# Recommendation tower: eleven instead of twelve tables as one-hot products, thirty gathers released by other gates

## The chip, the cores and the metric

The kernel runs on all 8 cores of one Trainium2 chip. Each core takes 256 of the 2048 samples and works alone; the tables and weights are the same for all. The metric is the device time in microseconds of the slowest core, the median of several runs.

## The reference

For each sample 26 embedding rows of 128 numbers are looked up. With the sample's own "bottom" row they make 27 vectors. The 351 products between two different ones and the bottom row (479 numbers) go through three layers:

```
e = jnp.stack([tbl_0[ids[:, 0]], ..., tbl_25[ids[:, 25]]], axis=1)      # (2048, 26, 128)
all_emb = jnp.concatenate([r_bottom_output[:, None, :], e], axis=1)
gram = jnp.einsum('bfd,bgd->bfg', all_emb, all_emb)
z = gram[:, _TRIU_I, _TRIU_J]                                           # 351 products
h = jnp.concatenate([z, r_bottom_output], axis=1)
h = jnp.maximum(h @ W_top1 + b_top1, 0.0)                               # 479 -> 512
h = jnp.maximum(h @ W_top2 + b_top2, 0.0)                               # 512 -> 256
y = h @ W_top3                                                          # 256 -> 1
```

All is float32. The tables have 1000, 1250, 12500 or 125000 rows.

## The kernel before

**Two ways of looking up.** Twelve small tables (ONEHOT: ten of 1000 rows, then tables 1 and 3 of 1250) are loaded whole and multiplied by one-hot matrices on TensorE (PE). The other fourteen are gathered row by row with indirect DMAs that GpSimd (POOL) issues. Both ways end in XT, which holds for each of the 256 samples 27 columns of 128 numbers.

**One-hot products.** Tables are taken in pairs, the units 0 to 5. For each chunk k of a table (8 chunks for 1000 rows, 10 for 1250; VK) VectorE (DVE) makes a one-hot tile (L515) for both tables of the unit. PE multiplies (L340): the first two tables directly in float32, the others as two products, with table_hi, which ScalarE (ACT) makes (L628), and table_lo, which VectorE makes (L504). SyncE loads the tables in order; unit 5 reuses the space of earlier tables and waits for 4 used tables. Behind it SyncE issues the loads of the weights w1 and w2. ScalarE moves a unit's result to XT (L631). The semaphore table_used counts the tables that PE is done with.

**Gathers.** Each gather fetches 128 rows (64 KB); one per column of `rows`, 28 in all, numbered q. GROUPS puts them in twelve groups, six for each of two batch tiles of 128 samples: two groups of one gather (the last two tables, from `alone`), then four groups of three (32 samples of the twelve tables in `joined`). POOL issues them in order. Before some it waits for a gate: TABLES_BEFORE[q] tables used, SETS_BEFORE[q] sets of products done (gram_full), or BLOCKS_BEFORE[q] blocks of layer 1 done (h1_full). PE transposes a group once it has landed (transpose_rows, L358), and move_rows copies it to XT. The first eight groups stand after units, by ROWS_AFTER: the group with gathers 8, 9, 10 after unit 3 (the fourth unit), the one with 11, 12, 13 after unit 4.

**Gram products.** Four samples at a time are multiplied with themselves (L381). gram_products(v), v = 0 to 16, are sets of 16 samples (the last two of 8); the first 8 are tile 0. ScalarE and VectorE copy each set from PSUM (take_blocks). For a tile, make_pairs (VectorE) turns the blocks, make_packs copies them into dense columns, and PE transposes those (turn_high L404, turn_low L410).

**Layers.** bottom_of_layer_1 (L394) multiplies the bottom rows with their part of w1. layer_1 (L419, L425), layer_2 (L436) and layer_3 (L450) follow. bottom_of_layer_1(1) writes to the bank from which y of tile 0 is copied, so it waits for that copy (y_made).

The order of PE's work is written out by hand. Engines run their queues in order, and each waits on semaphores.

Of the kernel before, what the change touches and what calls it, by code (L numbers as in the profile page):

```python
# [16 lines left out]
TILE = 128  # L17
# [3 lines left out]

ONEHOT = [6, 7, 8, 9, 10, 12, 16, 21, 22, 25, 1, 3]
NO = len(ONEHOT)
VK = [-(-SIZES[t] // 256) * 2 for t in ONEHOT]
MAX_K = max(VK)
# [35 lines left out]
NG = sum(g[1] for g in GROUPS)  # L63


AFTER_TURN = [10, 11]


ROWS_AFTER = {0: [0, 1], 1: [2], 2: [3], 3: [4], 4: [5], 5: [6, 7]}

TABLES_BEFORE = {4: 1, 5: 1, 6: 2, 7: 2, **{q: q - 5 for q in range(8, 18)}}
SETS_BEFORE = {18: 1, 19: 3, 20: 5, 21: 7, 22: 9, 23: 10, 24: 11}
BLOCKS_BEFORE = {25: 1, 26: 3, 27: 4}


PACKS = [(1, 4), (5, 4)] + [(g, 3) for g in range(9, F, 3)]
# [4 lines left out]
NC = len(CHUNK_ROWS)  # L83
# [8 lines left out]
GW = F - 1  # L92

WARM_UP = 3

GE = "sem-ge"

# [20 lines left out]
def build():  # L118
# [23 lines left out]
    with ctx:  # L142
# [79 lines left out]
        h1_full = sem("h1_full")  # L222
# [72 lines left out]
        @block.gpsimd  # L295
        def _(pool):
            nc.gpsimd.memset(XT[:, :, F:], 0.0).then_inc(padding_set, 1)
            pool.wait_ge(index_ready, 16)
            for n, (gather, size, _, _, feature, _) in enumerate(GROUPS):
                if n == NGT - JOINED:  # L300
                    pool.wait_ge(index_made, 1)
                for q in range(gather, gather + size):
                    if q in TABLES_BEFORE:
                        pool.wait_ge(table_used, TABLES_BEFORE[q])
                    if q in SETS_BEFORE:
                        pool.wait_ge(gram_full, SETS_BEFORE[q])
                    if q in BLOCKS_BEFORE:
                        pool.wait_ge(h1_full, BLOCKS_BEFORE[q])
                    if feature >= JOINED:
                        source, row = alone[feature - JOINED], index[:, 0, q:q + 1]  # L310
                    else:
                        source, row = joined, row_index[:, q:q + 1]
                    nc.gpsimd.indirect_dma_start(rows[:, q, :], None, source,  # L313
                                                 bass.IndirectOffsetOnAxis(ap=row, axis=0)).then_inc(rows_ready[n], 16)

        @block.tensor
        def _(pe):
# [29 lines left out]
            def transpose_rows(n):  # L347
                gather, size, *_ = GROUPS[n]
                if n == 0:
                    pe.wait_ge(ident_ready, 16)  # L350
                if n >= 2:

                    pe.wait_ge(rows_moved[n % 2], n // 2)
                if n in AFTER_TURN:

                    pe.wait_ge(pairs_moved[n % 2], 1)
                for i in range(size):
                    last = nc.tensor.transpose(ps_rows[n % 2][:, i * 128:(i + 1) * 128],  # L358
                                               rows[:, gather + i, :], ident[:, :])
                    if i == 0:  # L360
                        last.wait_op(rows_ready[n], size * 16, GE)
                last.then_inc(rows_full[n % 2], 1)
# [44 lines left out]
            def turn_low(t):  # L407
                pe.wait_ge(packs_made[1], (t + 1) * (len(PACKS) - HIGH))
                for c in range(NC - 1):
                    last = nc.tensor.transpose(ps_low[:, c * TILE:(c + 1) * TILE], packed[:, c * 128:(c + 1) * 128], ident[:, :])  # L410
                    if c == 0:
                        last.wait_op(packs_made[0], t + 1, GE)
                last.then_inc(low_full, 1)
# [32 lines left out]
            def layer_3(t):  # L446
# [4 lines left out]
                                            stop=(c == C2 - 1)).wait_op(h2_made[c % 2], t + 1, GE)  # L451
                last.then_inc(y_full, 1)

            pe.wait_ge(zeros_set, 1)
            for _ in range(WARM_UP):
                nc.tensor.matmul(ps_rows[0][:, 0:TILE], h2[:, 0, 0, :], h2[:, 0, 0, :], start=True, stop=True)
# [3 lines left out]
            for u in range(NU):  # L460
# [2 lines left out]
                    spread_ids(u + IDS)  # L463
                for n in ROWS_AFTER.get(u, []):
                    transpose_rows(n)
            for v in range(6):
                gram_products(v)
            transpose_rows(8)
            for v in range(6, 10):
                gram_products(v)  # L470
            transpose_rows(9)
            bottom_of_layer_1(0)
            gram_products(10)
            gram_products(11)
            turn_high(0)
            turn_low(0)
            layer_1(0)
            transpose_rows(10)
            layer_2(0)
            gram_products(12)  # L480
            transpose_rows(11)
            gram_products(13)
            layer_3(0)
            bottom_of_layer_1(1)
            for v in range(14, 17):
                gram_products(v)
            turn_high(1)
            turn_low(1)
            layer_1(1)
# [4 lines left out]
        def _(dve):  # L494
# [25 lines left out]
            def move_rows(n):  # L520
                nc.vector.tensor_copy(*rows_views(n)).wait_op(rows_full[n % 2], n // 2 + 1, GE).then_inc(rows_moved[n % 2], 1)
# [66 lines left out]
            take_blocks(8)  # L588
            make_packs(0)
            take_blocks(9)  # L590
            move_rows(9)
            take_blocks(10)
            take_blocks(11)
            move_pairs(0)
            layer_1(0)
            layer_2(0)
            take_blocks(12)
            move_rows(11)
            take_blocks(13)
            layer_3(0)  # L600
            for v in range(14, 17):
# [9 lines left out]
        def _(act):  # L611
# [70 lines left out]
            for u in range(NU):  # L682
# [9 lines left out]
                        bottom_ready, 16, GE).then_inc(bottom_moved, 1)  # L692
                for n in ROWS_AFTER.get(u, []):
                    move_rows(n)
            for v in range(6):
                take_blocks(v)
            move_rows(8)
            for v in range(6, 9):
                take_blocks(v)
            make_packs(0)  # L700
# [1 line left out]
                take_blocks(v)  # L702
            move_pairs(0)
            layer_1(0)
            move_rows(10)
            layer_2(0)
            for v in range(12, 17):
                take_blocks(v)
# [75 lines left out]
```

## Time and profile before

| | |
|---|---|
| median of 3 runs | 90.41 us (89.9 to 91.0) |
| the profiled execution | 90.82 us |
| span of its slowest core (core 4) | 89.3 us |
| spans of the eight cores | 84.1 to 89.3 us |
| PE busy | 71.6 us (80%) |
| DVE / ACT / POOL busy | 49.5 / 42.2 / 32.6 us |
| moved by DMA on this core | 10.32 MB |

Times are counted from the first instruction of the core. PE is the TensorE matmul queue, DVE VectorE, ACT ScalarE, POOL GpSimd, SP SyncE. A float32 matmul stands as two records. The granted clock of TensorE is 1.00 at 2.4 GHz and 0.50 at 1.2 GHz. In a timeline row the bracket holds the idle time of the engine before the row and what ended it.

### The profile page before, as it was taken

What the parts mean: (1) busy time and instruction counts of PE and PEld (TensorE: products, weight loads), DVE (VectorE), ACT (ScalarE), POOL (GpSimd) and SP (SyncE); (2) the same over time, 40 slices, a digit from 0 to 9 for tenths busy, and PEclk for the clock granted to TensorE, in tenths of its full rate; (3) what the DMA queues carried; (4) which work ended last, traced back from release to release, by engine and by line L of the source; (5) the groups of instructions that cost most, each with busy time, mean ns of one, the idle gap of its engine ahead of it and who ended that gap; (6) DMA issues with size and microseconds to landing.
All of it is one profiled execution on the core that took longest, in us unless ns stands there. A gap on an engine that the chain in (4) does not pass through costs nothing.

```text
span 89.3 us, 1410 instructions; the slowest of 8 cores (84.1 to 89.3 us)
## 1 busy us (share of the span) xinstructions
PE 71.6 (80%) x478; PEld 64.8 (73%) x478; DVE 49.5 (55%) x119; ACT 42.2 (47%) x87; POOL 32.6 (37%) x33
## 2 busy tenths in 40 slices
PE   3395999999999904999994999885699487639981
PEld 3244778699899804999993999875599367529970
DVE  0439974499999999542000566883721452673111
ACT  2440136698988963303406578581615420650130
POOL 6187103868744580015444444461417300000000
PEclk9999999999999995559999999999999999997599
DMA  0499999999579998101100111101011200000000
GB/s 18 50 296 330 297 276 294 345 334 323 151 241 247 264 340 340 42 0 28 39 9 20 29 29 42 42 26 44 0 29 33 59 0 0 0 0 7 0 0 0
DMA packets 3511, 10.32 MB, mean 116 GB/s; under 512 B 1000, under 2 KB 1257, under 8 KB 3376
## 3 DMA queue, kind: packets, MB, share of 16 engines
q1 hardware_dynamic: 2594, 8.36, 29.8%
q0 software_dynamic: 896, 1.84, 7.8%
q8 instruction: 4, 0.07, 0.3%
q10 hardware_dynamic: 14, 0.04, 0.2%
q14 instruction: 3, 0.02, 0.1%
HBM read 10.23 MB, written 0.00 MB: 115 GB/s over the span
## 4 chain that ended last, share of the span: by engine, by line
PE 57%; DMA 20%; DVE 7%; ACT 7%; issue 5%; POOL 1%; SPq 0%; POOLq 0%; DVEq 0%
PE ps_onehot L340 29%; DMA rows<-joined,row_index 13%; PE ps_gram L381 12%; DMA stage<-small 7%; PE ps_rows L358 3%; PE ps_h L425 3%; DVE pairs L540 2%; PE ps_onehot L425 2%; ACT gram L642 2%; PE ps_h L436 2%; ACT gram L641 2%; ACT XT L634 1%; PE ps_h L419 1%; DVE gram L529 1%; POOL rows L313 1%
## 5 line engine op out<-in xcount | busy, mean ns | idle before, releaser
L313 POOL DMA_INDIRECT rows<-joined,row_index x24 | 26.4, 1101 | 27.1 <-PE ps_onehot L340 12.3
L340 PE MATMUL ps_onehot<-onehot,table_hi 128*128 128x256 f32 x84 | 22.9, 307 | 0.0
L340 PE MATMUL ps_onehot<-onehot,table_lo 128*128 128x256 f32 x84 | 22.3, 300 | 0.0
L515 DVE TENSOR_SCALAR onehot<-ids_rel 128x512 fp32r<-128x512 f32 x50 | 17.8, 425 | 2.8 <-ACT ids_rel L621 1.6
L381 PE MATMUL ps_gram<-XT 128*128 128x104 f32 x128 | 16.1, 276 | 2.9 <-ACT XT L634 1.3
L381 PEld LDWEIGHTS ps_gram<-XT 128*128 128x128 f32 x128 | 15.1, 191 | 3.8 <-issue 3.6
L340 PEld LDWEIGHTS ps_onehot<-onehot,table_hi 128*128 128x128 f32 x84 | 17.8, 211 | 0.0
L340 PEld LDWEIGHTS ps_onehot<-onehot,table_lo 128*128 128x128 f32 x84 | 17.7, 211 | 0.0
L628 ACT CAST table_hi<-stage 128x1024 fp32r<-128x1024 f32 (+1 forms) x10 | 11.0, 1096 | 9.2 <-DMA stage<-small 8.2
L504 DVE TENSOR_TENSOR table_lo<-stage,table_hi 128x1024 fp32r<-128x1024 f32 (+1 forms) x10 | 12.5, 1268 | 3.9 <-PE ps_onehot L340 2.2
L528 DVE COPY gram<-ps_gram 32x104 f32<-32x104 f32 (+1 forms) x17 | 5.3, 313 | 16.1 <-PE ps_gram L381 15.9
L641 ACT COPY gram<-ps_gram 32x104 f32<-32x104 f32 (+1 forms) x17 | 5.4, 316 | 11.7 <-PE ps_gram L381 10.3
L340 PE MATMUL ps_onehot<-onehot,stage 128*128 128x256 f32 x32 | 9.8, 479 | 1.3 <-DMA stage<-small 1.3
L631 ACT COPY XT<-ps_onehot 128x512 f32<-128x512 f32 x6 | 6.5, 1085 | 8.4 <-PE ps_onehot L340 8.4
L340 PEld LDWEIGHTS ps_onehot<-onehot,stage 128*128 128x128 f32 x32 | 7.8, 249 | 3.5 <-DVE onehot L515 1.9
L358 PE MATMUL ps_rows<-ident,rows 128*128 128x128 f32 x28 | 5.3, 298 | 5.4 <-DMA rows<-joined,row_index 5.4
L313 POOL DMA_INDIRECT rows<-alone,index x4 | 4.6, 1155 | 9.5 <-PE ps_onehot L340 7.4
L358 PEld LDWEIGHTS ps_rows<-ident,rows 128*128 128x128 f32 x28 | 3.3, 149 | 6.5 <-DMA rows<-joined,row_index 6.2
L634 ACT COPY XT<-ps_rows 128x384 f32<-128x384 f32 (+1 forms) x10 | 6.7, 713 | 1.4 <-PE ps_rows L358 1.4
L529 DVE COPY gram<-ps_gram 32x104 f32<-32x104 f32 (+1 forms) x17 | 5.4, 318 | 0.2
L642 ACT COPY gram<-ps_gram 32x104 f32<-32x104 f32 (+1 forms) x17 | 5.4, 318 | 0.2
L436 PE MATMUL ps_h<-h,w_sb 128*128 128x128 f32 x32 | 4.0, 279 | 0.0
(51 smaller groups left out, 57.2 us busy)
## 6 DMA issues: line engine op xcount, KB each, us to landing
stage<-small SPq DMA_DIRECT2D x10, 512.0 KB, 11.3
stage<-small SPq DMA_DIRECT2D x2, 640.0 KB, 8.1
w_sb<-w SPq DMA_DIRECT2D x1, 1024.0 KB, 12.5
w_sb<-w SPq DMA_DIRECT2D x1, 512.0 KB, 12.2
rows<-joined,row_index POOLq DMA_INDIRECT x24, 4.0
bottom<-bottom_t SPq DMA_DIRECT2D x1, 128.0 KB, 14.7
ident<-identity SPq DMA_DIRECT2D x1, 64.0 KB, 10.1
rows<-alone,index POOLq DMA_INDIRECT x4, 5.1
```

The costliest lines, as they stand in the source:

```text
L313: nc.gpsimd.indirect_dma_start(rows[:, q, :], None, source, bass.IndirectOffsetOnAxis(ap=row, axis=0)).then_inc(rows_ready[n], 16)
L340: last = nc.tensor.matmul(ps_onehot[u % 2][:, i * B:(i + 1) * B], part[:, k * D:(k + 1) * D], onehot[:, column_at(u, k) % RING, i, :].bitc ...
L358: last = nc.tensor.transpose(ps_rows[n % 2][:, i * 128:(i + 1) * 128], rows[:, gather + i, :], ident[:, :])
L381: last = nc.tensor.matmul(ps_gram[v % 2][:, i * S * GW:(i + 1) * S * GW], four.rearrange("p s f -> p (s f)"), four[:, :, 1:F], start=True, ...
L504: nc.vector.tensor_tensor(*lo_views(n), ALU.subtract).wait_op(hi_made, n - DIRECT + 1, GE).then_inc(lo_made, 1)
L515: columns_of_k = nc.vector.tensor_scalar(onehot[:, number % RING, 0:size, :], ids_rel[:, u % IDS, 0:size, :], float(k), None, ALU.is_equal)
L529: nc.vector.tensor_copy(*blocks[1]).then_inc(gram_moved[v % 2], 1)
L628: nc.scalar.copy(table_hi[:, n % HIS, 0:VK[n] * D], staged(n)).wait_op(table_ready[n], 16, GE).then_inc(hi_made, 1)
L631: nc.scalar.copy(*onehot_views(u)).wait_op(table_used, last_of(u), GE).then_inc(onehot_moved, 1)
L634: nc.scalar.copy(*rows_views(n)).wait_op(rows_full[n % 2], n // 2 + 1, GE).then_inc(rows_moved[n % 2], 1)
L641: nc.scalar.copy(*blocks[0]).wait_op(gram_full, v + 1, GE)
L642: nc.scalar.copy(*blocks[1]).then_inc(gram_moved[v % 2], 1)
```

## The change

Table 3 is no longer a one-hot table: eleven are left, the last unit has one table, and fifteen tables are gathered, three of them from `alone`. There are 30 gathers in 14 groups, seven for each tile. The gates are other ones. Tables: gather q from 10 on waits for q - 7 tables where it waited for q - 5 (from 8 on). Sets: gathers 19 to 29. The gate on h1_full is gone. ROWS_AFTER and PE's order are adapted: group 9 (one gather) is transposed after gram_products(1); after unit 3 PE transposes the group with gathers 9, 10, 11, after unit 4 the one with 12, 13, 14. bottom_of_layer_1(0) moves from before gram_products(10) to behind turn_low(0), bottom_of_layer_1(1) from before gram_products(14) to behind gram_products(16). keep_warm is new: four products whose result nobody reads, into a bank that is free by then.

```
-ONEHOT = [6, 7, 8, 9, 10, 12, 16, 21, 22, 25, 1, 3]
+ONEHOT = [6, 7, 8, 9, 10, 12, 16, 21, 22, 25, 1]
...
-AFTER_TURN = [10, 11]
-ROWS_AFTER = {0: [0, 1], 1: [2], 2: [3], 3: [4], 4: [5], 5: [6, 7]}
-TABLES_BEFORE = {4: 1, 5: 1, 6: 2, 7: 2, **{q: q - 5 for q in range(8, 18)}}
-SETS_BEFORE = {18: 1, 19: 3, 20: 5, 21: 7, 22: 9, 23: 10, 24: 11}
-BLOCKS_BEFORE = {25: 1, 26: 3, 27: 4}
+AFTER_TURN = [12, 13]
+ROWS_AFTER = {0: [0, 1], 1: [2, 3], 2: [4], 3: [5], 4: [6], 5: [7, 8]}
+TABLES_BEFORE = {5: 1, 6: 1, 7: 1, 8: 2, 9: 2, **{q: q - 7 for q in range(10, 19)}}
+SETS_BEFORE = {19: 1, 20: 2, 21: 4, 22: 5, 23: 7, 24: 8, 25: 9, 26: 10, 27: 11, 28: 11, 29: 11}
...
-                    if q in BLOCKS_BEFORE:
-                        pool.wait_ge(h1_full, BLOCKS_BEFORE[q])
...
+            def keep_warm():
+
+                pe.wait_ge(gram_moved[1], 2 * (len(GRAM_SETS) // 2))
+                for _ in range(KEEP_WARM):
+                    nc.tensor.matmul(ps_gram[1][:, 0:TILE], w1_sb[:, NC, 0:TILE], bottom[:, 0:TILE], start=True, stop=True)
...
-            for v in range(6):
+            gram_products(0)
+            gram_products(1)
+            transpose_rows(9)
+            for v in range(2, 6):
                 gram_products(v)
-            transpose_rows(8)
+            transpose_rows(10)
             for v in range(6, 10):
                 gram_products(v)
-            transpose_rows(9)
-            bottom_of_layer_1(0)
+            transpose_rows(11)
             gram_products(10)
             gram_products(11)
             turn_high(0)
             turn_low(0)
+            bottom_of_layer_1(0)
             layer_1(0)
-            transpose_rows(10)
+            transpose_rows(12)
             layer_2(0)
             gram_products(12)
-            transpose_rows(11)
+            transpose_rows(13)
             gram_products(13)
             layer_3(0)
-            bottom_of_layer_1(1)
             for v in range(14, 17):
                 gram_products(v)
+            bottom_of_layer_1(1)
+            keep_warm()
             turn_high(1)
             turn_low(1)
             layer_1(1)
...
-            for v in range(6):
+            take_blocks(0)
+            take_blocks(1)
+            move_rows(9)
+            for v in range(2, 6):
                 take_blocks(v)
-            move_rows(8)
+            move_rows(10)
```

The last piece is ScalarE's queue; the other move_rows of both engines only take the new group numbers.

On POOL the gathers stand as follows before, from the first one on (each row with the semaphore that it waits for):

```order
L313 DMA rows<-alone,index 128x128 [waits index_ready]
L313 DMA rows<-alone,index 128x128
L313 DMA rows<-joined,row_index 128x128 [waits index_made]
L313 DMA rows<-joined,row_index 128x128
L313 DMA rows<-joined,row_index 128x128 [waits table_used] x10
L313 DMA rows<-alone,index 128x128 [waits table_used] x2
L313 DMA rows<-joined,row_index 128x128 [waits table_used] x2
L313 DMA rows<-joined,row_index 128x128 [waits gram_full] x7
L313 DMA rows<-joined,row_index 128x128 [waits h1_full] x3
```

And in the changed kernel, where the same line is L310:

```order
L310 DMA rows<-alone,index 128x128 [waits index_ready]
L310 DMA rows<-alone,index 128x128 x2
L310 DMA rows<-joined,row_index 128x128 [waits index_made]
L310 DMA rows<-joined,row_index 128x128
L310 DMA rows<-joined,row_index 128x128 [waits table_used] x10
L310 DMA rows<-alone,index 128x128 [waits table_used] x3
L310 DMA rows<-joined,row_index 128x128 [waits table_used]
L310 DMA rows<-joined,row_index 128x128 [waits gram_full] x11
```

Five gathers go out without a gate instead of four, and the last eleven wait for sets alone.

On PE the second tile before, from gram_products(12) to turn_low(1):

```order
L381 MATMUL ps_gram<-XT 128x104 x4
L358 MATMUL ps_rows<-ident,rows 128x128 x3
L381 MATMUL ps_gram<-XT 128x104 x4
L450 MATMUL ps_onehot<-h,cols 1x128 x2
L394 MATMUL ps_h_0<-bottom,w_sb 128x128
L394 MATMUL ps_h_1<-bottom,w_sb 128x128
L394 MATMUL ps_onehot<-bottom,w_sb 128x128 x2
L381 MATMUL ps_gram<-XT 128x104 x8
L404 MATMUL ps_rows<-ident,packed 125x128
L410 MATMUL ps_rows<-ident,packed 128x128 x2
```

The same stretch in the changed kernel (L378 is L381 before, L355 is L358, L447 is L450, L391 is L394, L401 and L407 the turns):

```order
L378 MATMUL ps_gram<-XT 128x104 x4
L355 MATMUL ps_rows<-ident,rows 128x128 x3
L378 MATMUL ps_gram<-XT 128x104 x4
L447 MATMUL ps_onehot<-h,cols 1x128 x2
L378 MATMUL ps_gram<-XT 128x104 x8
L391 MATMUL ps_h_0<-bottom,w_sb 128x128
L391 MATMUL ps_h_1<-bottom,w_sb 128x128
L391 MATMUL ps_onehot<-bottom,w_sb 128x128 x2
L455 MATMUL ps_gram<-bottom,w_sb 128x128 x4
L401 MATMUL ps_rows<-ident,packed 125x128
L407 MATMUL ps_rows<-ident,packed 128x128 x2
```

The four products with the bottom rows now follow the last gram products, and the four of keep_warm (L455) stand between them and the turn.

In the first tile PE's stretch from gram_products(6) to the start of layer_1(0) reads in the changed kernel:

```order
L378 MATMUL ps_gram<-XT 128x104 x16
L355 MATMUL ps_rows<-ident,rows 128x128 x3
L378 MATMUL ps_gram<-XT 128x104 x8
L401 MATMUL ps_rows<-ident,packed 125x128
L407 MATMUL ps_rows<-ident,packed 128x128 x2
L391 MATMUL ps_h_0<-bottom,w_sb 128x128
L391 MATMUL ps_h_1<-bottom,w_sb 128x128
L391 MATMUL ps_onehot<-bottom,w_sb 128x128 x2
L416 MATMUL ps_h_0<-pairs_t,w_sb 128x128
```

The rows of L391 stood between the three transposes (L355) and the eight products behind them (L378) before.

## Rows read from the trace of the kernel before

**Rows 1.** The list of cores: span and mean granted clock.

```profile
core 4: 89.3 us, clock 0.943
```

**Rows 2.** The page, busy time (share of the span) and instructions, core 4.

```profile
PE 71.6 (80%) x478; PEld 64.8 (73%) x478; DVE 49.5 (55%) x119; ACT 42.2 (47%) x87; POOL 32.6 (37%) x33
```

**Rows 3.** PE's timeline (start, us, what, idle before), cores 4, 1, 0: after unit 3.

```profile
34.73 0.90 PE L358 MATMUL ps_rows<-ident,rows 128*128 128x128 f32 x3 [3.64 <-DMA rows<-joined,row_index]
...
32.44 0.55 PE L358 MATMUL ps_rows<-ident,rows 128*128 128x128 f32 x3 [3.11 <-DMA rows<-joined,row_index]
...
33.00 0.90 PE L358 MATMUL ps_rows<-ident,rows 128*128 128x128 f32 x3 [2.83 <-DMA rows<-joined,row_index]
```

**Rows 4.** The chain that ended last, core 4: start us, us, what.

```profile
18.33 3.83 PE ps_onehot L340 x32
...
25.79 8.90 DMA rows<-joined,row_index
...
34.73 0.90 PE ps_rows L358 x3
35.64 5.97 PE ps_onehot L340 x32
41.61 0.33 PE ps_rows L358 x3
41.94 4.81 PE ps_onehot L340 x40
...
46.77 1.01 ACT XT L631
...
69.12 2.55 DMA rows<-joined,row_index
```

**Rows 5.** Windows, core 4: length, busy by engine, then PEclk, DMA share, GB/s.

```profile
25.00:30.00 5.00, 5.00 (x45) 5.00 (x44) 5.00 (x11) 4.41 (x7) 2.10 (x3) 1.00 0.96 269
30.00:35.00 5.00, 1.36 (x11) 1.16 (x10) 5.00 (x11) 3.61 (x4) 3.04 (x2) 0.86 0.93 330
35.00:40.00 5.00, 5.00 (x25) 5.00 (x25) 2.84 (x4) 0.87 (x1) 0.18 (x1) 0.50 0.14 53
...
82.00:84.00 2.00, 2.00 (x11) 2.00 (x11) 0.40 (x2) 0.37 (x1) 0.00 (x0) 0.50 0.00 0
```

**Rows 6.** The page's clock line in 40 slices, core 0, then core 1.

```profile
PEclk9999999999999995699999999999999999985899
...
PEclk9999999999999999999999999999999999985899
```

**Rows 7.** PE's timeline, core 4: the waits of the middle and the end.

```profile
61.19 2.00 PE L381 MATMUL ps_gram<-XT 128*128 128x104 f32 x16 [0.96 <-DVE XT L521]
...
64.23 0.71 PE L419 MATMUL ps_h<-pairs_t,w_sb 125*128 125x128 f32 x4 [0.69 <-ACT pairs_t L660]
...
71.72 0.55 PE L358 MATMUL ps_rows<-ident,rows 128*128 128x128 f32 x3 [1.55 <-DMA rows<-joined,row_index]
...
74.29 0.68 PE L394 MATMUL ps_h<-bottom,w_sb 128*128 128x128 f32 x4 [0.63 <-DVE y L577]
...
79.53 0.37 PE L404 MATMUL ps_rows<-ident,packed 128*125 128x128 f32 x1 [1.73 <-ACT packed L650]
```

**Rows 8.** POOL's timeline, core 4: gathers 9, 10 and 24.

```profile
23.25 1.08 POOL L313 DMA_INDIRECT rows<-joined,row_index  x1 [0.30 <-issue]
25.79 1.08 POOL L313 DMA_INDIRECT rows<-joined,row_index  x1 [1.45 <-PE ps_onehot L340]
...
63.07 0.94 POOL L313 DMA_INDIRECT rows<-joined,row_index  x1 [2.44 <-PE ps_gram L381]
```

**Rows 9.** The chain that ended last, core 4: first and second tile.

```profile
65.39 0.91 PE ps_h L425 x8
...
75.42 0.89 PE ps_gram L381 x8
...
83.06 1.71 PE ps_onehot L425 x8
```

More of the change, by code:

```diff
@@ L94 @@
 WARM_UP = 3
+KEEP_WARM = 4
 GE = "sem-ge"
@@ L590, in _ @@
             take_blocks(9)
-            move_rows(9)
+            move_rows(11)
             take_blocks(10)
@@ L597, in _ @@
             take_blocks(12)
-            move_rows(11)
+            move_rows(13)
             take_blocks(13)
@@ L704, in _ @@
             layer_1(0)
-            move_rows(10)
+            move_rows(12)
             layer_2(0)
```

## The prediction

> **What bounds the kernel now.** I read the list of cores first [rows 1]. The profiled execution took 90.82 us and its slowest core, core 4, has a span of 89.3 us: about 1.5 us lie around the span, and I carry them over unchanged. The median of the runs shown is 90.41 us, 0.4 below this execution; the sum is made against 90.82.
>
> The page says that PE is busy for 80% of the span and no other engine for more than 55% [rows 2], and the chain of waits, read next, runs mostly through PE. PE's timeline then shows where it stands still. Four places matter on core 4:
>
> - After the fourth unit of one-hot products PE waits 3.64 us and goes on at 34.73 [rows 3]. The chain says for what: the gather issued at 25.79 lands 8.90 us later [rows 4].
> - Behind that stall the granted clock is 0.50, which is 1.2 GHz instead of 2.4 [rows 5]. The next 32 products take 5.97 us, where 32 took 3.83 before the stall [rows 4]. Core 0's clock line shows the same dip and core 1's does not [rows 6], although core 1 waited 3.11 us and core 0 only 2.83 [rows 3]. So a stall of this size makes the dip possible and does not decide it.
> - In the second batch tile PE waits 1.55 us for the last gather (at 71.72) and 0.63 us for the copy of y (at 74.29) [rows 7].
> - Before the last transposes PE waits 1.73 us for the packs, at 79.53 [rows 7]. Both clock lines dip there [rows 6], and core 4 is at 0.50 from 82 to 84 us [rows 5].
>
> **The change part by part.**
>
> *The table.* Table 3 leaves the last unit, which had two tables of 10 chunks with 2 products each. These 40 took 4.81 us [rows 4], 0.120 each. Twenty go: **-2.4**. The copy of that unit's result (L631, 1.01 us on the chain [rows 4]) has half the columns: I take half, **-0.5**, bounds 0 and -0.5. VectorE loses one table_lo and half of each of ten one-hots, SyncE one load of 640 KB; they lie beside PE's units and are costed at nothing. Two transposes come; three take 0.33 [rows 4], so **+0.2**. ScalarE's added copy of group 9 stands between two sets of products and is hidden by them; uncovered it would be a third of a 128x384 copy.
>
> *Gathers of the first tile.* One more gather goes out without a gate, so each later one slides into its predecessor's slot. The group that PE wants after its fourth unit now ends with gather 11 instead of 10. Number 10 waited for 5 tables and went out at 25.79. Number 11 waits for 4 tables, which have passed by then, so it only follows the gather of the slot 23.25, which takes 1.08, after the usual 0.30 [rows 8]: 24.63, which is 1.16 sooner. With the 8.90 us kept it lands at 33.5: **-1.2**. Bounds: 0, if gathers land at the old pace whenever they are issued, and -3.64, the whole wait.
>
> What holds a gather back so long decides this term. At 25.79 GpSimd was done with it after 1.08 us, at 63.07, with VectorE mostly idle, after 0.94 [rows 8]; yet one landed after 8.90 us and a late one, at 69.12, after 2.55 [rows 4]. In the first case the DMA engines are 0.96 and 0.93 busy and VectorE works without a break [rows 5]. I put the 6.3 us down to the loads in flight, since GpSimd's own part differs by 0.14. The Trainium skill ("SBUF — State Buffer", the box on the "DVE blocks DMA" trap under "SBUF: two separate sides") lays such a delay to VectorE locking GpSimd out of a shared port while it writes the descriptors. By that alone, with GpSimd's 1.08 as the whole delay, gather 11 would be there by 27.4, before PE asks, and stall and dip would be gone: the sum would end at 77.6. The measured 8.90 decides, and the sum does not use the rule.
>
> *Clock behind that stall.* Core 4 lost 5.97 - 3.83 = 2.1 us in the products and 0.4 in the transposes (0.90, of which not all is clock [rows 4]), 2.5 in all. Its stall shrinks to 2.5 us, and I take one shorter dip in place of the long one, at the price of the tail's dip below, 1.5: **-1.0**. Bounds: 0 and -2.5.
>
> *The middle.* bottom_of_layer_1(0) stood before gram_products(10), in a stretch that ends only when VectorE has copied the rows, at 61.19 [rows 7]. Moving it out gains nothing there and makes PE's idle time of 0.96 longer by its own time, for which I take the 1.13 us of its twin in the second tile (74.29 to 75.42 [rows 9]): about 2.1. Behind turn_low it takes the place of a wait of 0.69 that ends at 64.23 [rows 7], so layer_1 starts 0.44 late if all of the 1.13 counts; its first part is start-up, and I take **+0.3**, bounds 0.1 and 0.44.
>
> *Gathers of the second tile.* The last three waited for sets and then for h1_full, and the last went out at 69.12. They now need 11 sets, the gate that let one go at 63.07 [rows 8]. At 0.94 + 0.30 each the last goes out at 65.55 and lands, with 2.55 [rows 4], by 68.1. PE asks at 71.72 - 1.55 = 70.17. The wait goes, with 2 us to spare: **-1.55**. What is late next is VectorE's copy of these rows, which runs beside gram_products(13) and the products of layer 3.
>
> *bottom_of_layer_1(1).* gram_products(14) started at 75.42 [rows 9]. Without the wait for y and the products ahead of it it can follow layer 3's, which ended at 74.29 - 0.63 = 73.66: **-1.8**, bounds -1.1 (the products alone) and -1.8. The moved products (1.13) and the four new ones of keep_warm (as many again at most) fall into the wait of 1.73 before turn_high. Together they are at most 2.26: **+0.2**, bounds 0 and +0.5.
>
> *Clock of the tail.* That wait is now filled, so I expect no dip. Eight records of L425 took 1.71 in the second tile and 0.91 in the first [rows 9], and there are sixteen: **-1.6**, bounds 0 and -1.7.
>
> Sum: -2.4 - 0.5 + 0.2 - 1.2 - 1.0 + 0.3 - 1.55 - 1.8 + 0.2 - 1.6 = -9.35, and 90.82 - 9.35 = **81.5 us**, with core 4's place still the slowest.
>
> **The rivals.**
>
> 1. *The idle stretch moves to the middle.* PE stands still for about 2.1 us before gram_products(10). At the end 1.73 us was enough on every clock line [rows 6, 7]. A dip here costs about what the tail's did: 81.5 + 1.6 = 83.1 us. Against it: the waits of 1.55 and 0.63 us near 72 brought none.
> 2. *The gathers don't land sooner.* If they are served at a fixed pace while loads are in flight, number 11 lands at 34.69, and both of its terms are 0: 81.5 + 2.2 = 83.7 us. For it speaks that GpSimd's part is no different [rows 8]. Against it: there are 0.64 MB less to load, at 330 GB/s [rows 5] 1.9 us.
> 3. *The stall nearly vanishes*, because of these 1.9 us: up to 1.9 more, and its dip goes with it. With the dip alone gone 80.0 us, with both 78.1.
> 4. *The tail's clock drops all the same*: 81.5 + 1.6 = 83.1 us.
> 5. *Slower than before.* Gathers released sooner take the DMA engines from the table loads, and PE waits for tables in its units. A gather is 64 KB, at 330 GB/s [rows 5] 0.2 us. To undo the sum the tables would have to be late by 9.4 us in all, over 40 gathers' worth; one or two are ahead of the loads, and the removed table gives back more.
>
> **How the numbers follow.** Forecast 0.40, its own range 80.6 to 82.4; rival 1 0.20; rival 2 0.10; rival 3 0.18; rival 4 0.08; rival 5 0.02; the remaining 0.02 is a change of almost nothing. The range that holds 8 in 10 goes from 79.2, which leaves out the further half of rival 3, to 84.0, just above rivals 1, 2 and 4. A measurement of this kernel can tell about 1% from no change. Only rival 5 is slower by that much, only the last 0.02 lies within 1%, and all else is faster.
>
> **What would show it.** PE's row of the transposes before its fifth unit: a wait of 1.4 to 2.6 us on the slowest core, and the clock behind it. The row of gram_products(10): an idle time near 2.1, and a clock of 1.00 behind. No DMA wait ahead of the last group. gram_products(14) right behind layer 3's products. Less than 0.6 us idle before turn_high, a clock of 1.00 after it, and both halves of the last layer 1 near 0.9. The prediction is wrong if the first wait stays above 3 us, if the middle dips, or if waits for tables appear in the first units.

## The result and the profile after

The changed kernel takes **83.27 us** (median of 4 runs, 82.83 to 83.88) beside 90.52 us of the kernel before (median of 4 runs, 89.9 to 91.0). The ratio is 0.917, with a 95% interval from 0.909 to 0.925: faster, inside the range, and 1.8 us above the forecast of 81.5. The profiled execution took 82.83 us. Here and below a time is the median over all executions, with the lowest and the highest, while a ratio and its interval go by the fast executions alone (neither half of the chip behind the other at a lower clock, and within 1.5% of the kernel's fastest), so a ratio can differ a little from the quotient of two medians.

First the list of cores of the changed kernel (span, mean granted clock), which answers [rows 1]:

```profile
core 0: 77.1 us, clock 1.000
core 1: 78.6 us, clock 1.000
...
core 4: 81.3 us, clock 0.958
```

Core 4 is the slowest again, 8.0 us shorter than before. Its clock line on the page, in 40 slices (before, some cores had two dips of this kind, see [rows 6]):

```profile
PEclk9999999999999999659999999999559999999999
```

There are two dips still. The first is the one behind the stall. The second lies in slices 29 and 30, from 57 to 61 us: in the middle, where there was none before. The dip of the tail is gone. Six of the eight cores have the middle dip, cores 0 and 1 don't.

The chain of waits of core 4 from the gather that ended the stall (start us, us, what) answers [rows 4] and [rows 9]:

```profile
24.32 9.31 DMA rows<-joined,row_index
33.67 0.90 PE ps_rows L355 x3
34.58 4.81 PE ps_onehot L337 x32
...
39.72 2.41 PE ps_onehot L337 x20
42.15 0.59 ACT XT L638
...
43.31 2.00 PE ps_gram L378 x16
```

```profile
56.46 3.09 PE ps_gram L378 x16
59.54 0.25 PE ps_rows L401
...
60.22 0.67 PE ps_h L391 x4
60.89 0.45 PE ps_onehot L391 x4
61.33 0.45 PE ps_h L416 x4
...
68.83 1.12 PE ps_gram L378 x8
...
72.36 0.89 PE ps_gram L455 x8
73.25 0.30 PE ps_rows L401
...
75.96 0.89 PE ps_onehot L422 x8
...
79.52 0.28 DVE y L584
```

And the chain of the kernel before at the points that mark out stretches in both kernels:

```profile
48.25 5.95 PE ps_gram L381 x48
...
61.19 2.02 PE ps_gram L381 x16
...
64.23 0.71 PE ps_h L419 x4
...
87.50 0.28 DVE y L577
```

From such starts every stretch of core 4 can be set against its forecast (75.42 is in [rows 9], 79.53 in [rows 7]). The stretches bear the names of PE's groups of work: layer_1(0) is the first product with pairs_t (L419 before, L416 after), turn_high the transpose at L404 or L401:

| stretch, from start to start | before | after | change | forecast |
|---|---|---|---|---|
| up to gram_products(0) | 48.25 | 43.31 | -4.94 | -4.9 |
| up to gram_products(10) | 12.94 | 13.15 | +0.21 | 0 |
| up to layer_1(0) | 3.04 | 4.87 | **+1.83** | +0.3 |
| up to gram_products(14) | 11.19 | 7.50 | -3.69 | -3.35 |
| up to turn_high(1) | 4.11 | 4.42 | +0.31 | +0.2 |
| up to the last copy of y | 7.97 | 6.27 | -1.70 | -1.6 |
| sum | | | -7.98 | -9.35 |

The chain puts a piece that waited for nothing at the end of the piece ahead of it, a little after its real start. PE's timeline has layer_1(0) of the changed kernel at 61.17 instead of 61.33, turn_high(1) at 73.18 instead of 73.25, and gram_products(14) of the kernel before at 75.26 instead of 75.42. By these starts the last four rows read +1.67, -3.37, +0.08 and -1.63.

The forecast was 1.4 us too low for this execution. The third row alone missed by 1.5 (by 1.4 with the starts of the timeline). PE's timeline shows it (start, us, what, idle before); the first three rows answer [rows 3] and [rows 7], and the last stands without a wait where before had 1.73 us:

```profile
33.67 0.90 PE L355 MATMUL ps_rows<-ident,rows 128*128 128x128 f32 x3 [2.30 <-DMA rows<-joined,row_index]
...
56.46 3.09 PE L378 MATMUL ps_gram<-XT 128*128 128x104 f32 x16 [2.09 <-DVE XT L528]
...
66.84 0.49 PE L355 MATMUL ps_rows<-ident,rows 128*128 128x128 f32 x3
...
73.18 0.38 PE L401 MATMUL ps_rows<-ident,packed 128*125 128x128 f32 x1
```

PE now idles 2.09 us before gram_products(10), as forecast, and behind that the sixteen records take 3.09 us instead of 2.02. The window list of core 4 (length, busy by engine, clock, DMA share, GB/s) confirms that this is clock: 0.72 is the mean of a window with part of the dip in it. (The second line is a window of the tail, at full clock.)

```profile
55.00:60.00 5.00, 3.54 (x19) 3.57 (x20) 2.22 (x7) 1.70 (x6) 2.02 (x3) 0.72 0.11 31
75.00:77.00 2.00, 2.00 (x20) 2.00 (x19) 0.70 (x2) 0.47 (x2) 0.00 (x0) 1.00 0.03 8
```

### The profile page after: what moved, and what is told of

Its sections match the earlier page's. It is cut to its first block, busy times and chain, and to the rows that moved or that the text cites. A ratio compares the mean times of both kernels' runs of the same rounds, so it can differ in the third digit from the quotient of the medians.

```text
span 81.3 us, 1394 instructions; the slowest of 8 cores (77.1 to 81.3 us)
## 1 busy us (share of the span) xinstructions
PE 69.1 (85%) x468; PEld 62.4 (77%) x468; DVE 47.0 (58%) x118; ACT 41.0 (50%) x88; POOL 34.3 (42%) x35
## 4 chain that ended last, share of the span: by engine, by line
PE 52%; DMA 18%; issue 9%; POOL 6%; ACT 6%; DVE 5%; SPq 1%; POOLq 0%; DVEq 0%
PE ps_onehot L337 17%; PE ps_gram L378 15%; DMA rows<-joined,row_index 11%; DMA stage<-small 7%; POOL rows L310 6%; PE ps_h L433 4%; PE ps_rows L355 2%; PE ps_onehot L422 2%; PE ps_h L422 2%; ACT gram L649 2%; ACT gram L648 2%; ACT XT L641 2%; PE ps_onehot L447 1%; PE ps_h L391 1%; DVE pairs L547 1%
## 5 line engine op out<-in xcount | busy, mean ns | idle before, releaser
L310 POOL DMA_INDIRECT rows<-joined,row_index x24 | 26.7, 1114 | 17.9 <-PE ps_onehot L337 6.6
L378 PE MATMUL ps_gram<-XT 128*128 128x104 f32 x128 | 17.3, 289 | 3.7 <-DVE XT L528 2.1
L378 PEld LDWEIGHTS ps_gram<-XT 128*128 128x128 f32 x128 | 16.1, 202 | 4.8 <-issue 4.6
L337 PE MATMUL ps_onehot<-onehot,table_hi 128*128 128x256 f32 x74 | 19.4, 299 | 0.0
L337 PE MATMUL ps_onehot<-onehot,table_lo 128*128 128x256 f32 x74 | 18.8, 291 | 0.0
L522 DVE TENSOR_SCALAR onehot<-ids_rel 128x512 fp32r<-128x512 f32 (+1 forms) x50 | 16.8, 406 | 2.6 <-ACT ids_rel L628 1.6
L337 PEld LDWEIGHTS ps_onehot<-onehot,table_hi 128*128 128x128 f32 x74 | 15.0, 202 | 0.0
L337 PEld LDWEIGHTS ps_onehot<-onehot,table_lo 128*128 128x128 f32 x74 | 14.9, 202 | 0.0
L635 ACT CAST table_hi<-stage 128x1024 fp32r<-128x1024 f32 (+1 forms) x9 | 9.6, 1081 | 8.8 <-DMA stage<-small 7.6
L511 DVE TENSOR_TENSOR table_lo<-stage,table_hi 128x1024 fp32r<-128x1024 f32 (+1 forms) x9 | 11.0, 1246 | 1.4 <-ACT table_hi L635 1.4
L310 POOL DMA_INDIRECT rows<-alone,index x6 | 6.0, 998 | 9.0 <-PE ps_onehot L337 6.1
L638 ACT COPY XT<-ps_onehot 128x512 f32<-128x512 f32 (+1 forms) x6 | 6.1, 1018 | 4.9 <-PE ps_onehot L337 4.9
L355 PE MATMUL ps_rows<-ident,rows 128*128 128x128 f32 x30 | 6.0, 298 | 3.0 <-DMA rows<-joined,row_index 2.8
L641 ACT COPY XT<-ps_rows 128x128 f32<-128x128 f32 (+1 forms) x12 | 7.3, 668 | 2.0 <-PE ps_rows L355 2.0
L355 PEld LDWEIGHTS ps_rows<-ident,rows 128*128 128x128 f32 x30 | 3.7, 150 | 4.2 <-DMA rows<-joined,row_index 3.5
```

The lines of the kernel that those rows point to most:

```text
L310: nc.gpsimd.indirect_dma_start(rows[:, q, :], None, source, bass.IndirectOffsetOnAxis(ap=row, axis=0)).then_inc(rows_ready[n], 16)
L337: last = nc.tensor.matmul(ps_onehot[u % 2][:, i * B:(i + 1) * B], part[:, k * D:(k + 1) * D], onehot[:, column_at(u, k) % RING, i, :].bitc ...
L378: last = nc.tensor.matmul(ps_gram[v % 2][:, i * S * GW:(i + 1) * S * GW], four.rearrange("p s f -> p (s f)"), four[:, :, 1:F], start=True, ...
L511: nc.vector.tensor_tensor(*lo_views(n), ALU.subtract).wait_op(hi_made, n - DIRECT + 1, GE).then_inc(lo_made, 1)
L522: columns_of_k = nc.vector.tensor_scalar(onehot[:, number % RING, 0:size, :], ids_rel[:, u % IDS, 0:size, :], float(k), None, ALU.is_equal)
L635: nc.scalar.copy(table_hi[:, n % HIS, 0:VK[n] * D], staged(n)).wait_op(table_ready[n], 16, GE).then_inc(hi_made, 1)
```

## The experiments

My theory after the result: the idle time of 2.1 us before gram_products(10) lets the clock fall, and this alone costs what the forecast missed. Rivals: the new place of bottom_of_layer_1(0) costs by itself; or the gap to the forecast lies in the first stall, which differs from execution to execution. The other runs take the change apart.

**The changed kernel again.** 

> The changed kernel once more, on the chip of the three runs beside it, so that they can be compared with it as well as with the kernel before. All theories: 83.3 us, 8% below the kernel before; most cores with a clock of 0.50 for some microseconds behind the idle time before gram_products(10).

82.81 us (80.95 to 85.68) beside 90.4 of before. In the profile seven of eight cores dip in the middle.

**bottom_of_layer_1(0) back.**

```diff
             transpose_rows(11)
+            bottom_of_layer_1(0)
             gram_products(10)
...
             turn_low(0)
-            bottom_of_layer_1(0)
             layer_1(0)
```

> Undoes one part: bottom_of_layer_1(0) stands again between the transposes of group 11 and gram_products(10). Theory (the longer idle stretch brings the dip): PE idles for 1.0 us there instead of 2.1, the clock stays at 1.00 in the middle on all or nearly all cores, layer_1(0) starts 0.3 us sooner for the order alone, and the slowest core ends 1.5 to 2.0 us sooner: 81.5 us. Rival (the dip comes with the denser work before it, and not with the idle time): the clock drops as often, and the time is within 0.4 us of the changed kernel's.

80.91 us (79.67 to 81.17), 1.9 below the changed kernel beside it. In the profiled execution all eight cores show a clock of 1.000. PE's timeline of core 4:

```profile
53.36 2.00 PE L378 MATMUL ps_gram<-XT 128*128 128x104 f32 x16 [1.24 <-DVE XT L528]
...
56.41 0.71 PE L416 MATMUL ps_h<-pairs_t,w_sb 125*128 125x128 f32 x4 [0.70 <-ACT pairs_t L667]
```

1.24 us of idle time don't drop the clock, the products take 2.00, and the old wait of 0.7 before layer_1 is back: 3.05 us from the one start to the other, as before.

**The same pair once more, six executions of each.** 

> The changed kernel once more, beside the three others. 82.8 to 83.3 us; PE idle 1.9 to 2.2 us before gram_products(10), and the clock at 0.50 behind it on most cores.

> The changed kernel with bottom_of_layer_1(0) back before gram_products(10), a second time. Theory (the idle time before gram_products(10) drops the clock, and nothing else differs): 80.9 us, clock 1.00 on all cores. Rival (the first run of it fell on good executions): 82 to 83 us like the changed kernel beside it.

82.44 us (82.12 to 82.86), ratio to before 0.913 [0.906, 0.920], against 81.27 us (80.30 to 82.42), ratio 0.896 [0.887, 0.905]. The gain is 1.2 us by the medians (1.5 by the ratios) and was 1.9 in the first pair, so the rival that the first run had fallen on good executions may hold for a part of the 1.9. In the profile the clock is 1.00 on six cores; the other two (5 and 7) dip behind a first stall of 1.91 and 2.22 us, not in the middle. The executions without a profile agree: over all six, 39 of 48 cores have a mean clock of 1.00 with the products back, and 13 of 48 in the changed kernel.

**Something else in the idle time.** bottom_of_layer_1(0) stays where the change puts it:

```diff
             transpose_rows(11)
+            pe.wait_ge(rows_moved[0], 6)
+            for _ in range(4):
+                nc.tensor.matmul(ps_rows[0][:, 0:TILE], ident[:, :], ident[:, :], start=True, stop=True)
             gram_products(10)
```

> The changed kernel, bottom_of_layer_1(0) left behind turn_low(0), but four products of the identity with itself (nobody reads them; about 0.4 us at the full clock) put behind the last group of tile 0, where PE would idle. It tells apart why putting bottom_of_layer_1(0) back gained 1.9 us. Theory (PE must not idle that long ahead of gram_products(10); which work fills it doesn't matter): the wait falls from 2.1 to about 1.6 us, the dip in the middle goes on most or all cores, 81.2 to 81.6 us (0.3 to 0.6 above the version with the products put back, since bottom_of_layer_1(0) now stands on PE's path). Rival (what matters is where bottom_of_layer_1(0) stands behind the turn, ahead of layer_1(0), not the idle time): 82.8 to 83.3 us like the changed kernel, with the clock at 1.00 there.

80.96 us (80.09 to 84.70), ratio 0.890 [0.883, 0.897]. The four products are eight records and take 1.06 us, not the 0.4 that I had put down, so the idle time falls to 0.96 to 1.40 us. No core dips in the middle; core 7 dips behind a first stall of 2.46 us. Three of the eight executions took 83.3 us or more, with a lower mean clock on two or three cores, and they have no profile. PE's timeline of core 5:

```profile
50.10 1.06 PE L480 MATMUL ps_rows<-ident 128*128 128x128 f32 x8
52.36 2.00 PE L378 MATMUL ps_gram<-XT 128*128 128x104 f32 x16 [1.20 <-DVE XT L531]
54.20 0.29 PE L401 MATMUL ps_rows<-ident,packed 128*125 128x128 f32 x1
...
54.55 0.61 PE L391 MATMUL ps_h<-bottom,w_sb 128*128 128x128 f32 x4
...
55.44 0.69 PE L416 MATMUL ps_h<-pairs_t,w_sb 125*128 125x128 f32 x4
```

Products that nobody reads do what putting the real ones back did, so it is the idle time and not the place of bottom_of_layer_1(0). From gram_products(10) to layer_1 this version needs 55.44 - 52.36 = 3.08 us, against 3.05 with the products ahead: the new place of bottom_of_layer_1(0), at a full clock, costs nothing.

**Without keep_warm**, first in the changed kernel, then with bottom_of_layer_1(0) back as well:

```diff
             bottom_of_layer_1(1)
-            keep_warm()
             turn_high(1)
```

> Leaves out only the four products of keep_warm. The bottom products of tile 1 stay behind gram_products(16), so PE idles for about 0.8 to 1.0 us before turn_high(1) instead of 0.1. Theory that the moved bottom products alone are enough to keep the clock: no dip in the tail, the same time within 0.3 us, perhaps 0.1 sooner. Rival (keep_warm is what holds the clock): a clock of 0.50 behind turn_high on most cores, L422's second tile near 3.4 us instead of 1.8, and 1.5 us more, about 84.8 us.

> The changed kernel with bottom_of_layer_1(0) back and without the four products of keep_warm. Theory (bottom_of_layer_1(1) alone fills enough of the wait before L401, the four products lie in what is left of it): no difference from the version with them, 80.9 us, clock 1.00 to the end. Rival (keep_warm holds the clock in the tail in some executions): 81.5 to 82.5 us, rows of the tail at 0.50 on some cores.

82.17 us (81.21 to 84.72), ratio 0.912 [0.895, 0.928], and 81.28 us (79.80 to 84.37), ratio 0.888 [0.877, 0.899]: no difference that these executions can tell from the versions with it (82.81 and 81.27). PE's timeline of core 4 of the second, and then of the version that has both bottom_of_layer_1(0) back and keep_warm:

```profile
64.58 0.66 PE L378 MATMUL ps_gram<-XT 128*128 128x104 f32 x4 [0.40 <-ACT gram L648]
...
66.97 0.37 PE L401 MATMUL ps_rows<-ident,packed 128*125 128x128 f32 x1 [0.82 <-ACT packed L656]
```

```profile
66.12 0.66 PE L378 MATMUL ps_gram<-XT 128*128 128x104 f32 x4 [0.40 <-ACT gram L649]
...
68.52 0.38 PE L401 MATMUL ps_rows<-ident,packed 128*125 128x128 f32 x1
```

From the last gram products to the turn it takes 2.39 us without the four products and 2.40 with them (before: 79.53 - 77.14 = 2.39). ScalarE's packs set that time. Behind the 0.82 us of idle time that is left, none of the sixteen cores dips in the tail; keep_warm is not needed, since bottom_of_layer_1(1) alone had shortened the wait enough.

**The gates on h1_full back**, with bottom_of_layer_1(0) back:

```diff
-SETS_BEFORE = {... 25: 9, 26: 10, 27: 11, 28: 11, 29: 11}
+SETS_BEFORE = {... 25: 9, 26: 10}
+BLOCKS_BEFORE = {27: 1, 28: 3, 29: 4}
```

> The changed kernel with bottom_of_layer_1(0) back before gram_products(10) (the run e1, 80.9 us, every core at full clock), and the last three gathers behind 1, 3 and 4 blocks of layer 1 again, as in the kernel before. Theory (these gates were worth the wait of 1.5 us before the last group): the last gather goes out about 4 us later, the wait of 1.4 to 1.6 us ahead of the last group's transposes is back, and nothing else moves: 80.9 + 1.5 = 82.4 us. Rival (the end of the second tile is bound by the copies of the blocks, so that the wait is hidden): within 0.4 us of e1.

81.85 us (81.42 to 84.90), ratio 0.906 [0.893, 0.918], where I expected 82.4. The wait ahead of the last group is back on all cores, 1.30 to 1.53 us, and brings no dip (clock 1.000 on every core of the profile). PE's timeline of core 0:

```profile
64.24 0.55 PE L358 MATMUL ps_rows<-ident,rows 128*128 128x128 f32 x3 [1.53 <-DMA rows<-joined,row_index]
```

The median is only 0.6 to 0.9 above the 81.27 and 80.91 of the version without these gates. What the first stall adds or spares from one execution to the next is as large as this difference, so the size of the term rests on the row of the trace and not on the time.

**Only the new tail, on the kernel before.** bottom_of_layer_1(1) behind gram_products(16), and keep_warm:

```diff
-            bottom_of_layer_1(1)
             for v in range(14, 17):
                 gram_products(v)
+            bottom_of_layer_1(1)
+            keep_warm()
             turn_high(1)
```

> The kernel before with one part of the change alone: bottom_of_layer_1(1) behind gram_products(16) and keep_warm behind it. Gates, tables and the rest are those of before. Theory (the moved products free gram_products(14) and fill the wait before turn_high): the wait for y of 0.63 us is gone, gram_products(14) starts 1.8 us sooner against gram_products(13), the clock of the tail is 1.00 on all cores, 1.6 us less in L425 and what follows: 90.4 - 3.4 = 87.0 us. Rival (the clock falls in the tail whatever fills the wait, as it did on all eight cores): 88.7 us.

87.44 us (86.72 to 87.54) beside 90.85 of before: -3.4, which is the forecast's -1.8 and -1.6 together. In the profile no core dips in the tail. The clock line of core 4:

```profile
PEclk9999999999999996557999999999999999999999
```

The dip behind the first stall remains on four cores (1, 4, 5 and 7), and these have spans of 85.0 to 85.6 us; the other four have 79.6 to 82.0. Two of the four without a dip (cores 0 and 3) had stalls of 3.23 and 3.10 us.

**Twelve tables with sooner gates.** That version, and in it the gathers released one table or set sooner, h1_full dropped; 28 gathers:

```diff
-TABLES_BEFORE = {4: 1, 5: 1, 6: 2, 7: 2, **{q: q - 5 for q in range(8, 18)}}
-SETS_BEFORE = {18: 1, 19: 3, 20: 5, 21: 7, 22: 9, 23: 10, 24: 11}
-BLOCKS_BEFORE = {25: 1, 26: 3, 27: 4}
+TABLES_BEFORE = {5: 1, 6: 1, 7: 1, 8: 2, **{q: q - 6 for q in range(9, 18)}}
+SETS_BEFORE = {18: 1, 19: 3, 20: 5, 21: 7, 22: 8, 23: 9, 24: 10, 25: 11, 26: 11, 27: 11}
```

> Everything of e1 but the table: twelve one-hot tables and 28 gathers as in the kernel before, with one more gather without a gate, the others one table sooner, the last three behind 11 sets, and PE's tail as changed. Against e1 it shows what the table alone is worth, against e6 what the gates alone are worth. Theory: 20 products more in the last unit (2.4 us), a copy with twice the columns (0.5), two transposes less (0.2): e1 + 2.7 = 83.6 us, 3.4 us below e6. Rival (the 640 KB of table 3 also keep the gathers back, so that the stall after the fourth unit is longer than e1's): 84.5 us or more, with waits of 2 us and more there on most cores.

83.09 us (82.29 to 83.65), ratio 0.915 [0.901, 0.929]. The gates alone are worth 87.44 - 83.09 = 4.35 us: by the profile 1.5 for the last group, whose wait is gone. I put the rest down to the first stall, which is 0 to 1.87 us on the eight cores and dips on one, where it was 1.74 to 3.54 us and dipped on four. Going from twelve tables to eleven is worth 83.09 - 81.27 = 1.8 to 83.09 - 80.91 = 2.2, less than the 2.7 that I expected; the two versions also differ by one step in the gates, and no run separates that.

**The weights later.** The loads of w1 and w2 wait until the first tables are used, so that they don't run beside the gathers that PE waits for. In the changed kernel after the tables of unit 3:

```diff
+            sp.wait_ge(table_used, last_of(3))
             sp.dma_start(w1_sb[:, :, :], w1).then_inc(w1_ready, 16)
```

> SyncE waits for 8 used tables (the end of the fourth unit, near 31 us) before it issues the loads of w1 and w2, so that 1.5 MB are no longer in flight with the gathers 8 to 11. Theory (loads in flight hold the gathers back): the last table load is over by about 30 us, gather 11 lands 5 us or less after its issue instead of 9.3, at 29 to 30 us, the wait before the fifth unit's transposes goes from 2.3 us to below 0.5, and the slow clock behind it goes too: 2.0 to 3.5 us sooner on the slowest core, about 80.5 us, or 1.5 sooner where the middle dip then decides. Rival (VectorE locks GpSimd out while it writes descriptors, and VectorE works until 35.5 us as before): the landing stays at 8 to 9 us and the time is the same within 0.4 us. A second rival: the weights now come late or slow the gathers of the fifth unit, and PE waits there instead.

85.07 us (82.11 to 86.55). The median is 2.3 above that of the changed kernel beside it, but the ranges overlap, and the execution with the profile is the slowest of the four. In it the wait after the fourth unit is gone on every core; after the fifth unit five of the eight cores now wait, for 1.24 to 3.50 us. PE's timeline of core 5:

```profile
39.24 0.90 PE L356 MATMUL ps_rows<-ident,rows 128*128 128x128 f32 x3 [3.50 <-DMA rows<-joined,row_index]
```

Still this run answers what holds a gather back. The window from 25 to 30 us of core 4, and the landing times of the four gathers issued from 20 to 25.5, with the weights late:

```profile
25.00:30.00 5.00, 5.00 (x44) 5.00 (x44) 5.00 (x11) 4.38 (x7) 2.60 (x3) 1.00 0.37 96
...
DMA to landing us min/median/max: 3.0/4.6/4.9
```

The same two of the changed kernel (there the four were issued from 19.3 to 24.3):

```profile
25.00:30.00 5.00, 5.00 (x44) 5.00 (x43) 5.00 (x11) 3.82 (x6) 3.07 (x3) 1.00 0.92 260
...
DMA to landing us min/median/max: 6.0/8.4/9.3
```

VectorE is busy for 5.00 of 5 us in both. The DMA share is 0.37 against 0.92, and the landing time nearly halves. But the share of a window alone doesn't tell it: one window earlier, with the weights late and then in the changed kernel, it is the same.

```profile
20.00:25.00 5.00, 5.00 (x41) 4.63 (x40) 5.00 (x11) 4.79 (x9) 3.42 (x3) 1.00 0.95 301
...
20.00:25.00 5.00, 4.48 (x34) 3.92 (x33) 5.00 (x11) 5.00 (x10) 4.09 (x4) 1.00 0.95 286
```

The gathers issued in this window differ already: with the weights late the one from 20.1 landed after 4.7 us, in the changed kernel the one from 20.7 after 8.7. What the edit takes away is the 1.5 MB of w1 and w2, whose loads SyncE issues at 22.6 and 23.1 in the changed kernel. The loads of the tables are still there in both, and with the weights late the gather from 25.4, issued in the window with a DMA share of 0.37, landed after 3.0 us with VectorE busy all the time. Core 4 gained the most: on cores 5, 6 and 7 the medians went from 7.2, 6.8 and 6.6 us to 5.3, 5.3 and 5.1.

**The weights later still**, after unit 4, with bottom_of_layer_1(0) back and group 9 transposed after gram_products(5):

```diff
+            sp.wait_ge(table_used, last_of(4))
             sp.dma_start(w1_sb[:, :, :], w1).then_inc(w1_ready, 16)
...
-            gram_products(0)
-            gram_products(1)
-            transpose_rows(9)
-            for v in range(2, 6):
+            for v in range(6):
                 gram_products(v)
+            transpose_rows(9)
             transpose_rows(10)
```

> e1 with the loads of w1 and w2 behind 10 used tables (the end of the fifth unit, near 35 us) and group 9, which gram_products(8) needs first, transposed after gram_products(5) instead of after (1). In the run e3 (8 tables) the wait after the fourth unit was gone on all cores, and one of up to 3.5 us stood after the fifth, where the weights met gathers 12 to 14. Theory (whatever bulk load is in flight sets a gather's time to landing): here no group of the first tile waits more than 0.3 us, no dip, 0.5 to 2 us less than e1, 79.5 us. Rival (the weights now meet gathers 16 to 20, which gram_products(8) needs): a wait of 1 to 3 us after gram_products(5), and the time is e1's or worse.

81.74 us (79.76 to 82.90). In the profiled execution, of 79.76 us, no core waits for a gather of the first tile, all clocks are 1.000, and the slowest span is 78.2 us. But the other executions are up to 3.1 us longer, with lower mean clocks on one to three cores, and have no profile. A gain over the version with the weights in their old place is not shown.

## Why the prediction was right and where it was wrong

- **The table (-2.4, -0.5, +0.2): right on the rows.** Twenty products take 2.41 us where forty took 4.81, and the copy went from 1.01 to 0.59, which is -0.4. The two kernels that differ by the table (and a step in the gates) lie 1.8 to 2.2 us apart, where these terms sum to 2.7; what makes the rest is open.
- **First-tile gather (-1.2): right in result, by two errors that cancel in part.** It went out at 24.32 (said: 24.63) and took 9.31 us (said: 8.90), and PE went on at 33.67 instead of 34.73: -1.06. The wait is 2.30 us (said: 2.5, with bounds for the row of 1.4 to 2.6). Core 4 was the worst of its execution; the others waited 0 to 1.40.
- **What holds a gather back: loads in flight, as put down.** The Trainium skill ("SBUF — State Buffer", the box on the "DVE blocks DMA" trap under "SBUF: two separate sides") has GpSimd locked out of a port that it shares with VectorE, and unable to write the descriptors of a gather, while VectorE runs an operation in a mode that takes both ports. If that held the gathers back here, taking the loads of the weights away would not help; yet with VectorE as busy as ever, landings fell from a median of 8.4 to 4.6 us, and one took 3.0, where the last gathers of the changed kernel take 2.4 to 2.5 with VectorE partly idle. The measurement decides against it as the main cause; a small part of it these runs don't exclude.
- **Clock behind the stall (-1.0): right in size on this core.** Transposes and 32 products took 0.90 + 4.81 = 5.71 us, where they took 6.87: -1.16. One shorter dip stayed, as assumed; that it does so on a given core is luck, as other cores with stalls as long had none.
- **The middle (+0.3): wrong, the step that failed.** The middle dips, which the prediction itself had named as a sign that it is wrong. It had the idle time right ("about 2.1", measured 2.09) and let the clock stay up behind it; its own first rival said otherwise, with the tail's 1.73 us of idle time on every clock line as evidence. That rival came true, on 20 of the 24 cores in the three profiles of the changed kernel. It was priced at 1.6, like the tail's dip; the stretch lost 1.67 by the starts of the timeline (1.83 by those of the chain). The clock's part is 1.07 in the sixteen gram records (3.09 against 2.02), about 0.35 in the three transposes (0.68 against 0.33) and 0.2 in the first products of L391 (0.67 against 0.45). The move itself, which was given the +0.3, costs nothing (3.08 against 3.05 us in the run with the filler). Rival 1's 83.1 us lies 0.2 from the median. The measured time lies inside the range because the range was drawn wide enough for this rival; it lies outside the forecast's own 80.6 to 82.4.
- **What I weighed wrongly:** against the rival stood two waits, 1.55 and 0.63 us, that brought no dip. Both are shorter than 1.73, so they spoke for a limit between 1.55 and 1.73 as much as against a dip at 2.1. The row nearest in size should have had the greater weight. Nor does the length of one idle stretch settle it alone: core 1 had waited 3.11 us in the kernel before without a dip [rows 3, 6].
- **Second-tile gathers (-1.55) and bottom_of_layer_1(1) (-1.8): right.** -3.69 us together (-3.37 by the timeline) against -3.35. The last three gathers went out from 58.6 to 61.1 and landed after 2.4 to 2.5 us, so by 63.6, 3 us ahead of PE's row at 66.84. Putting the gates back brings a wait of up to 1.53 us back; the new tail alone brings 3.4, which holds the -1.8 and the clock's -1.6.
- **keep_warm and the moved products (+0.2): too much.** The stretch took 0.08 more by the timeline. The products lie wholly in the wait for the packs: 2.40 us with keep_warm, 2.39 without. That the table shows +0.31 comes from the chain's starts.
- **Clock of the tail (-1.6): right** (-1.70, or -1.63 by the timeline; the two halves of L422 take 0.89 each), but it is the moved bottom products that bring it, not keep_warm.
- **The stretch up to gram_products(10)** was costed at nothing and took 0.21 more. No run separates this.
- **The other rivals.** The gather landed sooner (rival 2), the stall didn't vanish on the slowest core (rival 3), the tail's clock held (rival 4), and no wait for tables grew (rival 5): on core 4 the one before the first unit is 0.59 us, where it was 1.26.

## What to carry to other kernels

Before work that fills a wait is moved elsewhere, ask what the idle time becomes, and compare it with the shortest idle time that already drops the clock in the same trace. It was worth 1.2 to 1.9 us here to leave 0.9 us of products in a wait, where they look as if they gained nothing. When gathers are late, look first at what else is in flight while they are; but bulk loads that were moved away from one wait met the next one here. The version to keep is the changed kernel with bottom_of_layer_1(0) ahead of gram_products(10), at 0.896 [0.887, 0.905] of the time before; keep_warm can go.

## What the runs showed that I had not expected

- **Idle time and clock.** Before gram_products(10), 1.90 to 2.29 us of idle time dropped the clock to 0.50 on 20 of 24 cores; 0.96 to 1.41 us dropped it on none of 32 (the two profiles with the products back, the filler, and the products back without keep_warm). 1.30 to 1.55 us at the last group didn't either, 1.73 us in the old tail did on all eight. From there on the length alone doesn't decide. At the first stall 1.87 us in the version with twelve tables was followed by a dip, while 2.51 us (core 6 of the first repeat), 3.11 and 3.39 us (cores 1 and 7 of the kernel before) left the clock at 1.00. What decides is open. It fits that the Trainium skill ("TensorE: Matmul & The Clock Gate", Part 1) has the gate follow PE's recent activity on a rhythm of its own that doesn't start with the kernel.
- **The weights only move the stall.** Held back to unit 3, they took away waits of up to 2.3 us and brought waits of up to 3.50.
- **The first stall differs from execution to execution.** The same code, in the version with bottom_of_layer_1(0) back, had eight clocks of 1.000 in one profile and two cores with stalls of 1.91 and 2.22 us and dips in the next. That the whole scatter of the times comes from there is not shown, since most executions have no profile.
